# Spreading the heads' fp16 halves by transfers between partitions in a fused cross-attention and mixture-of-experts block

### What is the reference?

```python
x = x + tanh(g_xattn[0]) * xattn_ref(ctx_1024, layernorm(x), ...)   # spectral convolution, gated, two FFNs
x = x + tanh(g_ffn[0]) * ffn_ref(layernorm(x), ...)

def ffn_ref(x, Wm, bm, expert_emb, W1, b1, W2, b2, Wo, bo):          # H, E, K = 8, 16, 2; HD = 32, I = 128
    h = x @ Wm + bm
    t = h.reshape(bs * L_ * H, HD)
    w = softmax(t @ expert_emb, axis=-1)
    topw, topi = top_k(w, K)
    hmid = gelu(einsum('td,edi->tei', t, W1) + b1, approximate=False)
    eo = einsum('tei,eio->teo', hmid, W2) + b2
    sel = take_along_axis(eo, topi[:, :, None], axis=1)
    out = (sel * topw[:, :, None]).sum(axis=1).reshape(bs, L_, d)
    return out @ Wo + bo
```

### What was edited?

The high halves of batch 0 (8 transfers of 32 partitions x 512 fp16) and all halves of batch 1 (12 transfers) are written to TS by DMA, issued by SyncE, and no longer copied by VectorE and ScalarE. VectorE still copies the low half of batch 0. Batch 1's transfers are issued after the weight transfers of the first four expert pairs. TensorE waits for the transfers of a batch ahead of the batch's first up product.

```diff
--- before.py
+++ after.py
@@ -45,7 +45,6 @@
-SPREAD_B = (8, 9)
@@ -258,6 +258,18 @@
+            def spread_heads(b):
+
+                for x, rows in ((HH, (0, 64)),) if b == 0 else ((HH, (0, 64)), (HL, (32,))):
+                    if b == 0:
+                        sp.wait_ge(a_hh, 2)
+                    else:
+                        sp.wait_ge(*((g_hh, 1) if x is HH else (g_hl, 1)))
+                    for r in rows:
+                        for q in range(4):
+                            sp.dma_start(TS5[r:r + 32, b, q, :, :].rearrange("p g n -> p (g n)"),
+                                         x[32 * q:32 * q + 32, 512 * b:512 * b + 512]).then_inc(l_ts[b], 16)
@@ -278,8 +290,11 @@
+            spread_heads(0)
             keep_weights(0)
             for m in range(N // 2):
+                if m == 4:
+                    spread_heads(1)
                 if m == E // 2:
                     keep_weights(1)
                 spread_weights(m)
@@ -324,10 +339,10 @@
                 if e == 0 and p == 0:
-                    pe.wait_ge(v_ts, 2 if b == 0 else 5)
                     pe.wait_ge(l_one, 16)
                     if b == 0:
-                        pe.wait_ge(a_ts, 1)
+                        pe.wait_ge(v_ts, 1)
+                    pe.wait_ge(l_ts[b], 128 if b == 0 else 192)
@@ -981,7 +996,6 @@
             low_heads(0)
-            spread(0, 0)
             ve.wait_ge(v_hl, 2)
             spread(1, 0)
             less_max(0)
@@ -1001,13 +1015,6 @@
-                if n == SPREAD_B[0]:
-                    ve.wait_ge(g_hh, 1)
-                    spread(0, 1)
-                    spread(2, 1)
-                if n == SPREAD_B[1]:
-                    ve.wait_ge(g_hl, 1)
-                    spread(1, 1)
@@ -1129,11 +1136,6 @@
             high_heads()
-
-            ac.wait_ge(a_hh, 2)
-            for q in range(4):
-                m = ac.activation(TS5[64:96, 0, q, :, :].rearrange("p g n -> p (g n)"), HH[32 * q:32 * q + 32, 0:512], ACT.Copy)
-            m.then_inc(a_ts, 1)
```

More of the change, by code:

```diff
@@ L214, in flamingo_kernel @@
         l_one = sem("l_one")
+        l_ts = [sem(f"l_ts{b}") for b in range(B)]
         l_w1 = [sem(f"l_w1{h}") for h in range(2)]
@@ L223, in flamingo_kernel @@
              "lg", "wt", "up", "down", "fin"))
-        (a_gb, a_ea, a_wnd, a_tanh, a_hid, a_zp, a_w1, a_xt, a_xth, a_s1h, a_zs, a_ws, a_silu, a_w2, a_xt2, a_silu2, a_s2h, a_xt3, a_hh, a_ts, a_ew, a_tn, a_gelu) = (
-            sem("a_" + n) for n in ("gb", "ea", "wnd", "tanh", "hid", "zp", "w1", "xt", "xth", "s1h", "zs", "ws", "silu", "w2", "xt2", "silu2", "s2h", "xt3", "hh", "ts", "ew", "tn",
+        (a_gb, a_ea, a_wnd, a_tanh, a_hid, a_zp, a_w1, a_xt, a_xth, a_s1h, a_zs, a_ws, a_silu, a_w2, a_xt2, a_silu2, a_s2h, a_xt3, a_hh, a_ew, a_tn, a_gelu) = (
+            sem("a_" + n) for n in ("gb", "ea", "wnd", "tanh", "hid", "zp", "w1", "xt", "xth", "s1h", "zs", "ws", "silu", "w2", "xt2", "silu2", "s2h", "xt3", "hh", "ew", "tn",
                                     "gelu"))
```

### What did one profiled run look like?

How to read it: one execution, slowest core, us unless ns; L and a number is a source line. 1 busy time by engine, 2 the same in 40 slices (tenths; PEclk the granted TensorE clock), 3 DMA queues, 4 the chain that set the end, 5 groups by cost and what they waited for, 6 DMA issues and landing times.

```text
span 164.8 us, 2413 instructions; the slowest of 8 cores (162.2 to 164.8 us)
## 1 busy us (share of the span) xinstructions
PE 141.7 (86%) x860; PEld 71.8 (44%) x860; DVE 102.8 (62%) x210; ACT 95.1 (58%) x118; POOL 58.6 (36%) x49
## 2 busy tenths in 40 slices
PE   6979697999998299789589998964669999999993
PEld 1348565468886288565115641211122223322252
DVE  4038777993527914179995169999994443433372
ACT  3910685356023070784997488644444997799930
POOL 2005000905104600400130041864668465466650
PEclk9999999999999758999965699999999999999999
DMA  3899999200000000000000697733402999571001
GB/s 70 236 263 253 216 257 369 89 0 0 0 0 0 0 4 0 2 0 0 0 0 32 162 180 170 175 112 97 130 1 73 245 230 233 99 189 54 0 4 64
DMA packets 6546, 16.52 MB, mean 100 GB/s; under 512 B 1505, under 2 KB 2913, under 8 KB 6306
## 3 DMA queue, kind: packets, MB, share of 16 engines
q1 hardware_dynamic: 6534, 16.37, 38.5%
HBM read 15.58 MB, written 0.79 MB: 99 GB/s over the span
## 4 chain that ended last, share of the span: by engine, by line
PE 54%; DVE 28%; DMA 5%; issue 4%; POOL 3%; ACT 3%; SPq 1%; DVEq 0%; POOLq 0%
PE PS L350 11%; PE PS L334 10%; PE PS L403 6%; DMA X<-in_x 5%; PE PS L572 4%; PE PS L584 4%; DVE XN L656 3%; PE PS L427 3%; DVE XA L833 3%; PE PS L597 2%; DVE HP L814 2%; PE PS L369 2%; POOL SM L1152 2%; PE PS L549 2%; DVE TS L738 2%
## 5 line engine op out<-in xcount | busy, mean ns | idle before, releaser
L1034 ACT ACTIVATE SPEC<-PS 128x1024 f32<-128x1024 f32 x40 | 38.8, 1027 | 8.8 <-PE PS L334 8.1
L334 PE MATMUL PS<-TS,EW 98*128 98x512 f16 x124 | 35.3, 406 | 2.5 <-ACT SPEC L1034 2.5
L1206 POOL TENSOR_TENSOR W<-W,XA 128x512 f32<-128x512 f32 x18 | 23.2, 1290 | 16.9 <-DVE XA L833 15.9
L334 PEld LDWEIGHTS PS<-TS,EW 98*128 98x128 f16 x124 | 9.8, 100 | 33.6 <-ACT SPEC L1034 16.7
L350 PE MATMUL PS<-SPEC,E 128*32 128x512 f32 x152 | 19.6, 603 | 4.2 <-DVE XA L833 3.9
L1152 POOL TENSOR_TENSOR SM<-SM 128x2 f32<-128x2 f32 (+1 forms) x6 | 5.4, 903 | 41.3 <-DVE SM L671 29.8
L1206 POOL TENSOR_TENSOR W<-W,XT 128x512 f32<-128x512 f32 x10 | 12.8, 1276 | 9.1 <-DVE XT L833 8.6
L833 DVE SCALAR_TENSOR_TENSOR XA<-PS,CV,HW 128x512 f32<-128x512 f32 x10 | 7.5, 745 | 5.8 <-PE PS L350 5.8
L833 DVE SCALAR_TENSOR_TENSOR XA<-PS,CV,S 128x512 f32<-128x512 f32 x9 | 6.6, 747 | 6.1 <-PE PS L350 6.1
L403 PE MATMUL PS<-W,HW 128*128 128x256 f32 x32 | 9.8, 474 | 0.0
L1048 ACT ACTIVATE XT<-PS,CV 128x256 f32<-128x256 f32 x4 | 2.0, 563 | 12.2 <-PE PS L369 12.2
(11 more groups left out here) (175 smaller groups left out, 266.4 us busy)
## 6 DMA issues: line engine op xcount, KB each, us to landing
S<-wtd SPq DMA_DIRECT2D x32, 128.0 KB, 3.5
HW<-wtd SPq DMA_DIRECT2D x32, 128.0 KB, 4.1
W<-in_w SPq DMA_DIRECT2D x2, 512.0 KB, 12.3
W<-in_w SPq DMA_DIRECT2D x1, 1024.0 KB, 17.6
EWF<-in_ew SPq DMA_DIRECT2D x1, 784.0 KB
E<-in_e SPq DMA_DIRECT2D x1, 640.0 KB, 19.5
CW<-in_cw SPq DMA_DIRECT2D x1, 512.0 KB, 6.0
X<-in_x SPq DMA_DIRECT2D x1, 512.0 KB, 8.0
```

Source lines behind the costliest of these rows:

```text
L334: m = pe.matmul(pre(k)[:, 512 * q:512 * q + 512], w, TS5[0:98, b, 2 * p + q, :, :].rearrange("p g n -> p (g n)"), start=True, stop=True)
L1034: ac.activation(HB[n % NH][p][:, :], pre(k), ACT.Gelu, scale=1.0 / (SC * SC)).then_inc(a_gelu, 1)
L1206: po.tensor_tensor(AC[b][:, :], AC[b][:, :], PR[n % 3][:, :], ALU.add).then_inc(g_ac, 1)
```

### How fast was the old version?

| | |
|---|---|
| device time, median of 3 runs | 166.84 us (166.2 to 178.92) |
| the profiled execution's own time | 166.71 us |
| its span, slowest core | 164.8 us (cores: 162.2 to 164.8) |
| TensorE matmul busy | 141.7 us (86%) |
| VectorE busy | 102.8 us (62%) |
| ScalarE busy | 95.1 us (58%) |
| GpSimd busy | 58.6 us (36%) |
| chain that ended last | PE 54%, DVE 28%, DMA 5%, issue 4% |

### What was expected?

It took batch 0 to be limited by SyncE's transfers ahead of TensorE's first up product, batch 1 by TensorE's fixed-order down products feeding VectorE: 166.8 + 1.0 - 0.6 = 167.2 us, range 164.9 to 169.3.

### What happened to the run time?

The kernel now needs 1.2% more time.

The kernel with the change takes 168.36 us (median; 168.21 to 169.14) against 166.79 us before. The ratio is 1.0119, 95% interval 1.0096 to 1.0142: 1.2% slower, clear of noise and within the 2% bound. It was forecast at 167.2 us, in a range of 164.9 to 169.3. Some executions of these kernels take 4 to 9% longer, with part of the cores at a lower granted clock, and the ratios in this document leave them out.

A forecast was written before the change was run, and what follows sets the result against it.

The forecast's parts named there:

- the old copies of batch 0 hid behind TensorE's feed-forward layer: Ahead of batch 0's first up product: high halves ready at 72.01 us, TensorE busy until the product begins at 76.13.
- The size of that delay: Batch 0's first up product: eight SyncE issues of 0.45 us, landing 1.7 us after issue, make it 0.8 to 1.2 late.
- the delay passes on to everything behind: After batch 0's first product: Gelus, tanh, routing, weights and batch 1's heads slip by as much; cost about 1.0 us.
- the copy spared on VectorE ahead of batch 0's routing: VectorE in batch 0: about 1.2 us spared only brings it sooner to waits for TensorE and the tanh.
- batch 1's 3.56 us of copies: VectorE in batch 1: most of the removed 3.56 us becomes waiting for down products; 0.6 us credited.
- batch 1's transfers would not be late: Twelve SyncE issues take 5.4 us from about 99, landing near 108, ahead of batch 1's products at about 112.
- The weight transfers behind them: Behind batch 1's twelve issues on SyncE: the next weight pair slips to 104.5 us, wanted near 114.
- The road to 171 us: Transfers queue behind weight transfers, batch 1 waits some 3 us, TensorE's clock lowers; slower by over 2%, chance 0.1.
- the forecast's 1.0 and 0.6: Whole kernel: about 1.0 us cost from batch 0's late first product, 0.6 us credit from batch 1's spared VectorE copies.

### Why was the prediction right, and which term was too small?

The main cause: the high halves of batch 0 are now spread by eight transfers that one engine, SyncE, issues one after another. They delay the first up product by 2.26 us on the mean of the cores (from 4.11 to 6.37 us after the halves are ready). With batch 0 alone by transfer a core's span ended 2.03 us later, and the kernel was 1.26% slower than before (interval 0.44 to 2.09%); with batch 1 alone 0.26% faster (-0.67 to +0.15%); with four transfers in place of eight for batch 0, and ScalarE copying the other half again, the first product was back at 4.12 us and the time at 0.9991 of before (0.9937 to 1.0046).

The mechanism was forecast as it came, but not its size: +0.4 us was forecast and +1.6 us measured. That the measured 168.36 us lies inside the forecast's 164.9 to 169.3 us is owed to the width of that range.

Point by point:

- That the old copies of batch 0 hid behind TensorE's feed-forward layer, and that the transfers would outlast it, was right: TensorE had no wait there before and has one of 2.07 us after, released by a DMA.
- The size of that delay was the term that failed. The forecast was 0.8 to 1.2 us. It took 0.45 us for an issue, from the transfers that read the routing weights back, and 1.7 us to landing, from their write to HBM. Measured were 0.62 us from issue to issue (0.57 to 0.58 of issue and 0.04 of gap) and 1.86 us. Seven spacings of 0.17 us more are 1.2 us, the landing 0.2: the first product is 2.26 us late, not 1.0. The price of an issue was carried over from transfers of another shape, 128 KB from HBM, to 32 KB between partitions.
- That the delay passes on to everything behind was right for the routing, whose weights come 2.19 us late, and a little too hard for the end. The forecast passed on all of it; with batch 0 alone by transfer 2.03 of 2.26 us arrived. That is a mean: this kernel's cores ended 0.4 to 3.3 us behind the mean of before, and which of them were late goes with the clock (below).
- That the copy spared on VectorE ahead of batch 0's routing brings nothing was borne out: batch 0's weights slip by 2.19 us, nearly the whole of the delay. VectorE now waits 0.75 us for TensorE's second layer and 2.65 us for the tanh, which stands behind two Gelus.
- That batch 1's 3.56 us of copies were worth about 0.6 us was right in kind and a little too much: leaving the spread of batch 1 out altogether gained 0.24% (0.4 us; interval -0.03 to 0.5%), and in place of the copies came 2.32 us of waits for down products. VectorE was busy nearly all the time, but where the copies stood TensorE, bound by its own order of two downs and two ups, had waited for it only 0.22 and 0.29 us. From 109 us on it did wait for VectorE, 1.44 and 2.15 us in the kernel before; the freed time was gone by then, as VectorE came to that point only 0.49 us sooner.
- That batch 1's transfers would not be late was right. The 12 issues took 7.7 us where 5.4 were expected, but the products that need them came later than forecast too: batch 1's first up product began at 121 us in the kernel before, not near 112, and after the change the last transfer landed at 107.8 us and that product began at 121.6 us. The weight transfers behind them had less room than forecast: in the slowest core they started 36.1 us after batch 0's high halves, not 32.5, and with four transfers for batch 0 the chain of waits passed through them. With batch 1 alone by transfer the kernel was no slower.
- The road to 171 us, transfers late for batch 1 and a lower clock behind a longer gap of TensorE, did not open as a whole. TensorE never waited for batch 1's transfers. The granted clock did fall sooner and stayed low longer (below), but the mean delay did not grow by it: 2.26 us at the first up product, 1.80 at the first down product.

With what each half alone did to the cores' spans, in place of the forecast's 1.0 and 0.6, the sum is 166.8 + 2.03 - 0.39 = 168.4 us, and measured were 168.36. So close an agreement is partly chance: in the whole change the spans end 1.80 us later, not 1.64, and the kernel's time is that of its slowest core.

The Trainium skill, Perfetto Trace Analysis, "What 'DMA-bound' means", tells of a sequencer whose track is solid DMA slices, and says that this window is descriptor generation and not data movement. The trace agrees: SyncE's eight slices fill 4.91 us with gaps of 0.04 us, while the busy digit of the DMA engines in the profile's slices there is at most 1 of 10.

### What carries over to other kernels?

Price a group of small transfers as (number - 1) x the spacing of the issuing engine + one landing, here 7 x 0.62 + 1.86 = 6.2 us for 256 KB in all, and set it against the time until TensorE needs the data (here 4.1 us): four fitted, with 3 x 0.62 + 1.86 = 3.7 us, and eight did not. Take the spacing from transfers of the same shape and, where none is in the trace, allow for a longer one; here it was 0.62 us against 0.46. An engine that is busy without a gap is not yet the bound: look at how long its consumer waits for it at the place where the work stands (0.22 and 0.29 us here, against 3.56 us of work removed).

### What did the runs show of the hardware that was not expected?

An issue of a 32 KB transfer between partitions holds SyncE longer than one of 128 KB from HBM that spreads a row over 32 partitions: 0.58 us against 0.42 (medians over the 8 cores after the change).

The granted clock fell sooner behind the wait for the transfers. Counted from batch 0's high halves it fell from 2.4 to 1.2 GHz (a granted share of 0.50) at 9.8 to 11.2 us in the eight cores before, and at 6.5 to 7.9 us in seven of the eight after. TensorE then ran at 1.2 GHz for about 10 us before and, in those seven cores, for about 14 us after.

How much of the delay reached the end goes with where this low stretch ended. Batch 1's head products begin 18.8 us after the high halves before and 20.9 us after the change. In five cores after, the clock was back at 21.2 to 21.6 us; there the head products took 2.1 to 2.2 us (2.5 to 3.2 in all cores before), the first down product came 1.4 us late and the span ended 1.0 to 2.1 us late. In the other three the clock was back at 23.4 to 23.6 us; there they took 3.1 us, the first down product came 2.5 us late and the span ended 1.9 to 3.3 us late. With batch 0 alone by transfer it is the same: three cores with head products of 2.0 to 2.2 us ended 0.4 to 1.5 us late, and five with 2.9 to 3.5 us ended 2.6 to 3.3 us late. This is a pattern in 16 cores of two executions, and no run changed the clock by itself. One more thing is open: in the core that ended latest in each of the two, VectorE had also waited 4.20 and 3.73 us for batch 1's weight transfers, against 1.85 to 2.66 us in the cores before and 1.68 to 3.10 us with batch 1 alone by transfer; why these landed later was not tested.

Seven of the eight cores had a second stretch at 1.2 GHz after the change, between 109 and 119 us, where VectorE was the slower engine; before, none had it. It cost little. With batch 1 alone by transfer four of eight cores had it and the kernel was no slower, and with batch 0 alone, which lost as much as the whole change, only two had it. In the slowest core after, VectorE came from the multiplication ahead of it to the one behind it in 3.61 us (114.86 to 118.47), against 3.50 us before (114.61 to 118.11).
